# Two pairs of accumulator copies, eight probability buffers and a weight load in four pieces, in a fused transformer layer

**Trace summary.** How to read it: one execution, slowest core, us unless ns; L and a number is a source line. 1 busy time by engine, 2 the same in 40 slices (tenths; PEclk the granted TensorE clock), 3 DMA queues, 4 the chain that set the end, 5 groups by cost and what they waited for, 6 DMA issues and landing times.

```text
span 2972.0 us, 42929 instructions; the slowest of 8 cores (2960.6 to 2972.0 us)
## 1 busy us (share of the span) xinstructions
PE 2832.2 (95%) x15194; PEld 1302.5 (44%) x15194; DVE 1345.2 (45%) x1761; ACT 908.4 (31%) x986; POOL 175.2 (6%) x332
## 2 busy tenths in 40 slices
PE   4899799797999999999999999999999999999999
PEld 2445344343444444444444444444444444444444
DVE  4444333265744334347434455334344336344474
ACT  4789799977211111111111110111111111111110
POOL 0000000000111000000000000111000000000000
PEclk9999999999999999999999999999999999999999
DMA  7111311132675455556444477655344446555564
GB/s 166 16 23 27 51 27 20 44 101 45 157 129 79 68 101 101 102 101 151 98 96 96 96 166 192 103 77 76 79 96 96 96 97 149 101 100 102 101 158 133
DMA packets 106059, 283.51 MB, mean 95 GB/s; under 512 B 29056, under 2 KB 46592, under 8 KB 86016
## 3 DMA queue, kind: packets, MB, share of 16 engines
q0 software_dynamic: 46976, 202.20, 38.2%
q1 hardware_dynamic: 58880, 78.55, 8.6%
HBM read 439.63 MB, written 34.73 MB: 160 GB/s over the span
## 4 chain that ended last, share of the span: by engine, by line
PE 88%; DMA 4%; ACT 3%; DVE 2%; issue 2%; SPq 0%; DVEq 0%; POOL 0%; ACTq 0%; POOLq 0%
PE ps_f L1329 57%; PE ps_f L1361 15%; PE ps_f L732 7%; PE ps_f L802 5%; PE ps_f L701 3%; ACT pbuf L875 2%; DMA rb<-dend 1%; DMA xr<-xtm 1%; PE ps_f L644 1%; DMA mat<-bsp 1%; PE ps_f L630 1%; PE ps_f L1189 1%; DMA dend<-rden 0%; DMA raw<-w 0%; DMA xres<-xst 0%
## 5 line engine op out<-in xcount | busy, mean ns | idle before, releaser
L1329 PE MATMUL ps_f<-mat,wsum 128*128 128x512 bf16 x5760 | 1260.1, 380 | 8.9 <-DVE mat L1573 7.8
L1329 PEld LDWEIGHTS ps_f<-mat,wsum 128*128 128x128 bf16 x5760 | 564.3, 98 | 692.9 <-issue 17.3
L875 ACT ACTIVATE pbuf<-ps_f,cneg 128x1024 bf16<-128x1024 f32 x512 | 547.8, 1117 | 78.0 <-PE ps_f L701 34.6
L1329 PE MATMUL ps_f<-mat,raw 128*128 128x512 bf16 x2304 | 509.0, 379 | 0.0
L1361 PE MATMUL ps_f<-mat,raw 128*128 128x512 bf16 x2048 | 442.7, 379 | 1.2 <-DMA raw<-w 1.2
L732 PE MATMUL ps_f<-pbuf,v_sb 64*128 64x512 bf16 x2048 | 341.4, 381 | 52.1 <-PE ps_f L732 26.0
L1329 PEld LDWEIGHTS ps_f<-mat,raw 128*128 128x128 bf16 x2304 | 225.4, 98 | 271.8
L1361 PEld LDWEIGHTS ps_f<-mat,raw 128*128 128x128 bf16 x2048 | 200.3, 98 | 243.5 <-issue 2.5
L1636 DVE TENSOR_TENSOR c2buf<-ps_f,c2buf 128x512 f32<-128x512 f32 x72 | 49.8, 692 | 509.4 <-PE ps_f L1329 509.4
L1471 ACT ACTIVATE btile<-ps_f,sh_sb 128x512 bf16<-128x512 f32 x64 | 44.1, 689 | 601.6 <-PE ps_f L1329 601.6
L701 PE MATMUL ps_f<-q_sb,k_sb 64*128 64x512 bf16 x1024 | 203.0, 378 | 10.8 <-ACT pbuf L875 10.2
(11 more groups left out here) (146 smaller groups left out, 1797.4 us busy)
## 6 DMA issues: line engine op xcount, KB each, us to landing
raw<-h POOLq DMA_DIRECT2D x128, 1024.0 KB, 10.3
raw<-w POOLq DMA_DIRECT2D x128, 256.0 KB, 4.1
raw<-w POOLq DMA_DIRECT2D x16, 1024.0 KB, 11.9
bsp<-btile SPq DMA_DIRECT2D x60, 256.0 KB, 11.5
mat<-bsp SPq DMA_DIRECT2D x8, 1920.0 KB, 12.0
xr<-xtm SPq DMA_DIRECT2D x16, 512.0 KB, 15.1
rb<-dend SPq DMA_DIRECT2D x64, 128.0 KB, 3.0
xres<-xst POOLq DMA_DIRECT2D x32, 256.0 KB, 5.7
```

The lines of the kernel that those rows point to most:

```text
L875: sc.activation(pbuf[:, (it % NPB) * 1024:(it % NPB + 1) * 1024], ps_f[:, (it % 2) * 1024:(it % 2 + 1) * 1024], AF.Exp, bias=cneg[:, u:u + ...
L1329: ins = t.matmul(dst, wt[:, k * 128:(k + 1) * 128], mat[:, k * 512:(k + 1) * 512], start=(start and k == 0), stop=(k == NP - 1), skip_grou ...
```

**Timings so far.**

| | before |
|---|---|
| time, median of 3 | 2981.37 us (2976.92 to 3179.4) |
| the profiled execution's own time | 2973.55 us |
| its span, slowest core | 2972.0 us |
| TensorE matmuls busy | 2832.2 us (95%) |
| VectorE busy | 1345.2 us (45%) |
| ScalarE busy | 908.4 us (31%) |
| ScalarE busy in 150 to 300 us | 44.83, 44.76 and 44.71 us of each 50 |
| ScalarE busy in 300 to 350 us | 33.90 us of 50 |
| ScalarE busy in 500 to 550 us | 47.96 us of 50 |
| 2 MB load of `wo_sb`, issue to landing | 17.2 us, issued at 328.7 us |

**Task.**

```python
x = x + attn(layernorm(x))
x = x + ffn(layernorm(x))

def attn(x):                       # per head h
    q, k, v = x @ wq + bq, x @ wk + bk, x @ wv + bv
    p = softmax(q @ k.T / 8)
    return concat_heads(p @ v) @ wo.T + bo

def ffn(x):
    h = silu(x @ w1.T * s1) * (x @ w2.T * s2)
    h = gelu(h @ h1.T * sh1)
    h = gelu(h @ h2.T * sh2)
    return h @ w3.T * s3
```

**Modification.**

`sE` and `sO` become two buffers each, used by even and odd blocks. The copy of a block's accumulators waits for the divide of the block before the last instead of the last. The room for the second pair comes from `pbuf`, which has 8 buffers of 1024 instead of 10 and begins 4 KB later. The load of `wo_sb`, one DMA ahead of the load of the keys' weights for pair 6, becomes four DMAs of a quarter each, behind the loads of the weights of pairs 6 and 7. The timetable is computed with the new number of buffers and the new condition. The first pair lies where the feed-forward's weights will land, so GpSimd waits for one divide more there.

```diff
-NPB = 10
+NPB = 8
...
-            job(("C", I), "DVE", 1.4, [("V", it, 0), ("V", it, 1), ("D", I - 1) if I else None], (0, 0))
+            job(("C", I), "DVE", 1.4, [("V", it, 0), ("V", it, 1), ("D", I - 2) if I >= 2 else None], (0, 0))
...
-    pbuf = at("pbuf", 139264, NPB * 1024, BF16)
+    pbuf = at("pbuf", 143360, NPB * 1024, BF16)
...
-    sE = at("sE", 167936, 512, F32)
-    sO = at("sO", 169984, 512, F32)
+    sE = [at("sE0", 139264, 512, F32), at("sE1", 167936, 512, F32)]
+    sO = [at("sO0", 141312, 512, F32), at("sO1", 169984, 512, F32)]
...
                     for w, j, b in wloads[4:]:
-                        if (w, j) == ("k", 6):
-                            g.wait_ge(sem["pd"], idx_of[("v", 7)] + 1)
-                            g.wait_ge(sem["vp"], TC)
-                            g.dma_start(wo_sb, wo_d).then_inc(sem["wo"], 16)
...
                         load_w(w, j)
                         content[b] = (w, j)
+                        if j in (6, 7) and w != "q4":
+                            g.wait_ge(sem["pd"], idx_of[("v", 7)] + 1)
+                            g.wait_ge(sem["vp"], TC)
+                            o = 2048 * (2 * (j - 6) + (w == "q"))
+                            g.dma_start(wo_sb[:, o:o + 2048], wo_d[:, o:o + 2048]).then_inc(sem["wo"], 16)
...
-                        sy.dma_start(den[:, 0:4], sE[64:65, :]).then_inc(sem["da"], 16)
-                        sy.dma_start(den[:, 4:8], sO[0:1, :]).then_inc(sem["da"], 16)
+                        sy.dma_start(den[:, 0:4], sE[I % 2][64:65, :]).then_inc(sem["da"], 16)
+                        sy.dma_start(den[:, 4:8], sO[I % 2][0:1, :]).then_inc(sem["da"], 16)
...
-                                t.wait_ge(sem["wo"], 16)
+                                t.wait_ge(sem["wo"], 16 * 4)
...
                         v.wait_ge(sem["rnd"], 2 * TC * (I + 1))
-                        if I >= 1:
-                            v.wait_ge(sem["ml"], 2 * I)
-                        v.tensor_copy(sE, pbank(4)).then_inc(sem["ev"], 1)
-                        v.tensor_copy(sO, pbank(5)).then_inc(sem["ev"], 1)
+                        if I >= 2:
+                            v.wait_ge(sem["ml"], 2 * (I - 1))
+                        v.tensor_copy(sE[I % 2], pbank(4)).then_inc(sem["ev"], 1)
+                        v.tensor_copy(sO[I % 2], pbank(5)).then_inc(sem["ev"], 1)
...
                             g.wait_ge(sem["rnd"], 2 * NS)
+                            g.wait_ge(sem["ml"], 2 * (NB - 1))
```

More of the change, by code:

```diff
@@ L1023, in divide @@
                         v.wait_ge(sem["dc"], 32 * (I + 1))
-                        v.tensor_mul(q_sb[0:64, o:o + 512], sE[0:64, :], rb[0:64, :]).then_inc(sem["ml"], 1)
-                        v.tensor_mul(q_sb[64:128, o:o + 512], sO[64:128, :], rb[64:128, :]).then_inc(sem["ml"], 1)
+                        v.tensor_mul(q_sb[0:64, o:o + 512], sE[I % 2][0:64, :], rb[0:64, :]).then_inc(sem["ml"], 1)
+                        v.tensor_mul(q_sb[64:128, o:o + 512], sO[I % 2][64:128, :], rb[64:128, :]).then_inc(sem["ml"], 1)
                     def finish(x):
```

**Forecast.** The prediction took ScalarE's exponentials to set attention's pace. It summed -12 us for the late broadcast, -2 for other copy waits and +2 for fewer buffers to -12 us, 2981 to 2969 us, range 2954 to 2983 us.

**After the run.** The edit hardly moved the run time (+0.42%).

The change made the kernel slower: median 2990.27 us (2983.1 to 2997.51, 9 executions) against 2983.23 us for the kernel before, measured beside it; the ratio is 1.0042 with a 95% interval of [1.0031, 1.0052], some 12 us. The ratio leaves out four of the nine executions of the kernel before (3179 to 3464 us, in a slower state), which raise its median; the other five took 2976 to 2983 us.

The account below looks back on a forecast made before the run.

Parts of the forecast that it names:

- two buffers of probabilities fewer: Attention: ScalarE may run two exponentials, 2.2 us, less far ahead of the values; charged 2 us in all.
- The late broadcast: Attention near 330 us: the weights' load delays a broadcast to 17.77 us; about 12 of ScalarE's 13.9 us wait won.
- the other waits for copies: Attention: TensorE's six other waits for copies sum to 5.4 us; perhaps 2 us of them go.
- four loads spread out: Output projection's weights: quarter loads, spread out, should leave each broadcast only some microseconds late.
- The second pair of copies: Attention: lets the next block's copy go ahead of the late divide, tolerating about one block, 18 us.
- Attention, put at about 640 us: Where the change acts: ScalarE sets the pace, 512 exponentials of 1117 ns making 572 us of about 640.
- The strongest way to a slower time: Attention: eight buffers run out 2.2 us earlier at 23 waits, 51 us, ending about 3019 us; slower by over 2%: 0.02.

Follow-up runs that it names:

- the pieces alone: The kernel before with only the 2 MB output-projection weight load split into four, keeping ten buffers and one pair of copies: ratio 1.0013 [0.9979, 1.0046].

**Why the prediction was wrong.**

A block, below, is a pair of heads with 512 queries: 16 steps, each with two score matmuls, one exponential on ScalarE and four value matmuls. At its end VectorE copies the accumulators out, and only then can the next block's values start. Attention is 32 blocks, 512 exponentials.

**The main cause: the order that is computed for eight buffers.** The change made the kernel some 12 us slower instead of 12 us faster. The prediction of 2969 us charged two buffers of probabilities fewer with 2 us, as a matter of room at run time. That term is the step that failed: it measured 14 us. The order of all instructions comes from a simulation at build time that knows the number of buffers. With eight buffers alone, one pair of copies and one load, the kernel took 1.0046 [1.0025, 1.0067] times the time before, 14 us; with the order of eight but ten buffers in memory it took 1.0055 [1.0030, 1.0079] times. Room at run time gives none of the loss back.

**Where the order costs time: late in attention, by TensorE's clock.** Near 670 us TensorE waits for a copy, 2.67 us before and 2.09 us after, on every core, and in most of them the granted clock falls to the lower level, 1.2 of 2.4 GHz. In the order for ten the scores are then five steps ahead of the values, six value matmuls follow in each of four steps, and full clock is back in about 5 us on the core shown. In the order for eight they are three steps ahead, each step has four value matmuls, and the clock stayed low for 30 us on that core, which cost about 9 us there. From the 472nd exponential to the last, cores with the order for eight whose clock came back need 44 to 45 us, as in the kernel before (43.8 us on the mean), and the others mostly 50 to 54 (46 to 63). The means are 50.6 us in the change and 49.8 with eight buffers alone: 6.7 and 6.0 us lost here.

With one extra, unread matmul per step in the last three blocks the low stretch was gone from all cores, the mean was 44.9 us, and the time fell from 1.0042 to 1.0011 of that before, about 9 us. So the low clock, and not the order by itself, is the loss in this stretch. The prediction did not speak of the clock at all. That the larger backlog is what brings the clock back is argued from these two orders and not tested: 11 of 32 cores with the order for eight (four kernels) did not stay low either, and what decides it on a core stays open. The Trainium skill, "TensorE: Matmul & The Clock Gate", section "A second HAM failure mode: psum-queue depth-cycling", tells of a kernel in which frequent short idles between groups of matmuls make the clock swing between its levels. This trace agrees only in part: with the same idle 0.26 us in each step TensorE kept full clock in the kernel before and stayed at the low level for 30 us in the change, without swings.

**The late broadcast: right in kind, too large in size.** The prediction saw that the 2 MB load makes a broadcast late and stops TensorE for 12.3 us, and took 12 us as won. On the mean of the cores this wait was 10.3 us before and 3.5 us after, 6.8 us won. With the pieces alone it was 5.3 us. The 2 us hoped for from the other waits for copies did not come: six of them made 5.4 us before, and on the slowest core after, seven make 8.7 - 3.4 = 5.3 us. On one core of the change the long wait was gone altogether, and there the late low stretch did not come either: that core's span was 2952.0 us, where the cores before took 2960.6 to 2972.0. The prediction counted on four loads spread out. The first two quarters leave within 1.05 us of each other on core 3, with a load of weights between them, since all three stand behind one wait of GpSimd, and a broadcast in their midst still took 11.3 us. With the pieces alone attention ended 6.2 us sooner, and the clock stayed up, though the time, 1.0013 [0.9979, 1.0046], does not settle the gain.

**The second pair of copies: not used.** The prediction said that the next block's copy could go ahead of the late divide. The wait that forbids it was indeed taken away, but the build-time order has the divide of a block ahead of the next block's copy in all 32 blocks, and VectorE ran them so. When these two pieces were exchanged by hand at the place of the load, TensorE's wait fell from a mean of 3.5 us to 0.2 us. The Trainium skill, "TensorE: Matmul & The Clock Gate", section "Architectural detail: the array is 16× 32×32, not 1× 128×128", calls VectorE strictly first in, first out. The trace agrees, with the copy directly behind the divide at 345.31 us in the change and ahead of it in the exchanged kernel.

**The sum.** Predicted were -12 us for the load, -2 for the other copies and +2 for the buffers. (Attention, put at about 640 us, ran for some 617 from the first exponential to the last; no term hangs on it.) On the mean of the cores the end of attention moved by -6.2 us with the pieces alone and by +14.7 us with eight buffers alone, +8.5 together; the change moved it by +5.3 us (721.3 to 726.6), and by +9.1 on the latest core (725.3 to 734.4). The metric takes the slowest core. In the profiled execution of the change that is core 1, which lost time behind attention too: it took 2257.3 us from the last exponential to its end, the other cores 2240 to 2251; no run shows why. The strongest way to a slower time that the prediction named, buffers that run out at run time 2.2 us sooner at each of 23 waits for 51 us, is not what happened: on the slowest core ScalarE's waits for values grew by 3.4 us in total.

**What stays open.** Of the 14.7 us with eight buffers alone 8.7 are there before the late stretch: 3.2 by the 192nd exponential, at 331.6 us before, where ScalarE's waits for values had grown by 2.9 us, and the rest up to the 472nd, in part from a low clock on one core from 528 to 552 us. With ten buffers in memory and the order of eight ScalarE waited for scores instead in the first part, with about the same loss, 2.7 us. No run with the order for eight takes this part of the loss away. Extra matmuls in a second stretch, from about 525 to 573 us, did not make the kernel faster by its times: 1.0043 [1.0017, 1.0069], with two neighbouring cores at a mean clock of 0.982 to 0.985 in seven of eight executions, none of them traced.

**What to carry to other kernels.**

Where a program computes its order from a model, a smaller buffer count is a change of the whole order: compare the orders of the two kernels, not only the waits for the buffers. A second buffer helps only if some engine's order puts the later write ahead of the earlier read. And where two engines alternate in short steps, look at the granted clock by stretch, on every core: the same steps took 1.08 us at full clock and 1.73 us at the low level.

**What the runs showed of the hardware.**

In the change TensorE stayed at its lower clock for 30 us on one core while it was busy for 25.31 of them. A stall of about 2 us (2.09) came just before, and the same stall, in the same program, had no such stretch behind it on another core: that core ended attention at 709.6 us and the others at 720.7 to 734.4 us. With one more matmul in each step, no core stayed low for more than 6.8 us behind the same stall. A broadcast of 128 KB, 3.0 us in the median, took 16.73 us on core 3 beside a load of 2 MB, and 11.30 us beside two loads of a quarter.
